# Reading x for the residual out of the accumulator tiles in the hop stage of a four-layer graph network

### Which function is being tuned?

```python
def spmm(edge_row, edge_col, edge_val, dense):
    msgs = edge_val[:, None] * dense[edge_col]
    return jax.ops.segment_sum(msgs, edge_row, num_segments=N_NODES)
# layer 0
h = jnp.maximum(_layernorm(x), 0.0)
support = h @ weight
h1 = spmm(src, dst, edge_weight, support)
h2 = spmm(src, dst, edge_weight, h1)
x = x + relu(hop_w[0] * h1 + hop_w[1] * h2 + h)
# layer 1 begins
h = jnp.maximum(_layernorm(x), 0.0)
# three layers: h @ W_self + mean over in-neighbours of h @ W_neigh + bias
```

### What does the change do?

SyncE loads x into `acc` in seven transfers of seven tiles (the last of six) and one of the last, partial tile. It issues them once the table has been stored from `acc` and VectorE has folded `acc` into `keep`. VectorE waits once for all eight ahead of the stage, and resid reads the tile of `acc` instead of `nx`; the stage's load step on SyncE is gone. GpSimd clears the tile behind resid as before.

```diff
+            sp.wait_ge(hop_table_out, 16)
+            sp.wait_ge(psem("S_w"), 1)
+            for t in range(0, TILES, OUT_TILES):
+                whole = min(OUT_TILES, N // P - t)
+                sp.dma_start(acc[:, t:t + whole, :], x[t * P:(t + whole) * P, :].rearrange("(t p) d -> p t d", p=P)
+                             ).then_inc(hop_x_in, 16)
+            sp.dma_start(acc[0:LAST_ROWS, TILES - 1, :], x[(TILES - 1) * P:N, :]).then_inc(hop_x_in, 16)
-            sp.wait_ge(added, GROUP + 2 * STEPS)
-
-            def load_x(t, i, b):
-                n = rows_of(t)
-                if not first(t):
-                    sp.wait_ge(HOP.v.sem, HOP.v.at("resid", t - 2))
-                sp.dma_start(nx[b][0:n, :], node_rows(x, t, n)).then_inc(HOP.load[b], 16)
...
-            walk_sp([("load", 3), ("x", 2), ("store", -2)], dict(load=load_x, x=put_x, store=put_table))
+            walk_sp([("x", 2), ("store", -2)], dict(x=put_x, store=put_table))
...
-                dve.wait_ge(HOP.load[b], 16 * i + 16)
-                nc.vector.scalar_tensor_tensor(wide(ny[b]), tile(keep, t), 0.0, wide(nx[b]), ALU.max, ALU.add
+                nc.vector.scalar_tensor_tensor(wide(ny[b]), tile(keep, t), 0.0, tile(acc, t), ALU.max, ALU.add
                                                ).then_inc(HOP.v.sem, 1)
+            dve.wait_ge(hop_x_in, 16 * (TILES // OUT_TILES + 1))
```

More of the change, by code:

```diff
@@ L319, in gnn @@
         hop_table_out = sem("hop_table_out")
+        hop_x_in = sem("hop_x_rows_in")
         groups_of = [-(-(CHUNK_GROUPS - k) // LAP) for k in range(LAP)]
```

### What did one profiled run look like?

How to read it: one execution, slowest core, us unless ns; L and a number is a source line. 1 busy time by engine, 2 the same in 40 slices (tenths; PEclk the granted TensorE clock), 3 DMA queues, 4 the chain that set the end, 5 groups by cost and what they waited for, 6 DMA issues and landing times. The chain is left out here.

```text
span 9327.8 us, 122876 instructions
## 1 busy us (share of the span) xinstructions
PE 5844.9 (63%) x21003; PEld 4265.4 (46%) x21004; DVE 5037.2 (54%) x10233; ACT 2185.0 (23%) x5885; POOL 5430.6 (58%) x5953
## 2 busy tenths in 40 slices
PE   6666665765666555556555566553556689976655
PEld 4444544553444444445444444442444444444444
DVE  7677776775444545554454445556444433334444
ACT  1444444332333410002000020001000034443332
POOL 0366665004777557775777757775777710027776
PEclk8777777998777788888887888886777799987777
DMA  1222223664333333333333333333333334333333
GB/s 37 79 86 86 86 82 120 189 191 137 105 105 105 115 119 105 105 105 100 105 105 105 106 98 105 105 105 111 104 105 105 105 128 136 135 123 105 105 105 116
DMA packets 570907, 1019.46 MB, mean 109 GB/s; under 512 B 107669, under 2 KB 395084, under 8 KB 570820
## 3 DMA queue, kind: packets, MB, share of 16 engines
q0 software_dynamic: 263648, 723.34, 25.8%
q1 hardware_dynamic: 295988, 288.31, 9.6%
q10 hardware_dynamic: 11184, 6.83, 0.3%
HBM read 757.50 MB, written 260.58 MB: 109 GB/s over the span
## 5 line engine op out<-in xcount | busy, mean ns | idle before, releaser
L1477 PE MATMUL ps_sum<-ring,onehot 128*128 x11648 | 3789.2, 493 | 2793.6 <-SPq L412 1361.7
L1477 PEld LDWEIGHTS ps_sum<-ring,onehot 128*128 128x128 f32 x11648 | 2876.3, 254 | 3706.0 <-issue 3148.4
L847 POOL DMA_INDIRECT ring<-table,stage x3920 | 3708.5, 946 | 1267.6 <-issue 1147.0
L1192 DVE TENSOR_TENSOR acc<-acc,ps_sum 128x256 f32 x4992 | 2098.3, 420 | 2623.8 <-PE ps_sum L1477 2011.3
L819 POOL DMA_INDIRECT by_src<-ring,stage x784 | 834.7, 1065 | 551.6 <-ACT stage L660 326.9
L1433 PE MATMUL ps_sum<-acc,keep 128*128 x1664 | 617.5, 551 | 473.7 <-DVE keep L1124 473.7
L847 POOL DMA_INDIRECT ring<-rel_table,stage x784 | 741.4, 946 | 281.2 <-issue 274.8
L1433 PEld LDWEIGHTS ps_sum<-acc,keep 128*128 128x128 f32 x1664 | 471.1, 290 | 603.3 <-issue 498.1
L631 ACT COPY stage<-D_idx 128x8 int32 (+1 forms) x294 | 57.2, 197 | 2826.0 <-PE ps_sum L1477 2824.5
L1379 PE MATMUL ps_sum<-ring,nhT 128*128 128x512 f32 x1568 | 711.1, 596 | 0.6
L862 POOL COPY acc<-zeros 128x256 f32 (+1 forms) x245 | 103.5, 423 | 1017.7 <-ACT nh L741 706.6
(11 more groups left out here) (185 smaller groups left out, 3849.3 us busy)
## 6 DMA issues: line engine op xcount, KB each, us to landing
ring<-by_src SPq DMA_DIRECT2D x98, 1056.0 KB, 5.3
rel_table<-onehot SPq DMA_DIRECT2D x392, 256.0 KB, 2.1
ring<-table,stage POOLq DMA_INDIRECT x3920, 2.7
table<-nt SPq DMA_DIRECT2D x196, 128.0 KB, 1.7
by_src<-ring,stage POOLq DMA_INDIRECT x784, 2.4
ring<-rel_table,stage POOLq DMA_INDIRECT x784, 2.7
nx<-in_x_dram SPq DMA_DIRECT2D x96, 128.0 KB, 2.1
hD<-nh SPq DMA_DIRECT2D x49, 128.0 KB, 1.7
```

Of the source, the lines that this page charges most:

```text
L847: nc.gpsimd.indirect_dma_start(out=ring[:, slot, 0:D], out_offset=None, in_=table, in_offset=bass.IndirectOffsetOnAxis(ap=stage[:, slot:sl ...
L1192: nc.vector.tensor_tensor(a, a, ps_sum[:, j:j + 1, :], ALU.add).then_inc(added, 1)
L1477: ins = nc.tensor.matmul(ps_sum[:, j:j + 1, :], onehot[:, GROUP * (k % 2) + j, :], ring[:, ds(slot, 1), 0:D], start=True, stop=True)
```

### What were the times without the change?

| what | us |
|---|---|
| median of 3 runs (lowest to highest) | 9323.82 (9323.41 to 9330.29) |
| the profiled execution | 9329.61 |
| its span | 9327.8 |
| VectorE busy in the span | 5037.2 |
| ScalarE busy | 2185.0 |
| TensorE busy (matmul) | 5844.9 |
| GpSimd busy | 5430.6 |
| 3205 to 3320, the hop stage: TensorE, VectorE, ScalarE, GpSimd busy | 72.90, 67.45, 72.35, 19.67 of 115 |
| 2000 to 2400, end of pass 0 and begin of pass 1: the same | 239.38, 246.81, 123.56, 152.84 of 400 |

### Did it help?

Run time stayed within half a per cent, down by 0.22%.

The changed kernel takes 9302.7 us (median of 14 runs, 9299.42 to 9308.73), the kernel before 9323.14 us (14 runs on the same chips, 9320.77 to 9330.29): 20.4 us less, ratio 0.9978 with a 95% interval of 0.9970 to 0.9985. The profiled execution took 9301.66 us, its span is 9299.9 us.

A forecast was written before the change was run, and what follows sets the result against it. The prediction took the hop stage as held by the residual addition's wait for x, with ScalarE's loop close behind. It summed 9323.8 - 18 + 3 to about 9309 us, between 9299 and 9322.

The forecast's parts named there:

- the sum: Whole kernel: 9323.8 - 18 + 3, about 9309 us; 18 us gained in the hop stage, 2 to 4 us lost in gathers.
- The chance for faster by over 0.2%: Whole time: faster by over 0.2% with chance 0.35, within 0.2% with 0.58, slower by over 0.2% with 0.07.
- the wait for the load: Hop stage, VectorE's residual addition: 40.9 us in 45 waits for x; removing it gives 48 x 0.33 = 16 us.
- ScalarE's loop: Hop stage: relu, TensorE's transposes, three ScalarE copies, next relu; 1.92 and 1.84 us, limiting the stage to about 1.9 us a tile.
- Pass 1 was charged 2 to 4 us: Start of the second half: loading 6.4 MB of x costs the gathers a tenth to a fifth of about 19.9 us.
- The start of the stage: Hop stage, ahead of the first residual addition: the first load's 2.1 us latency goes too, 2 us gained.
- The other limit: Hop stage: storing the residual through two buffers limits a tile at about half a store's latency plus an addition, under 1.9 us.

### Why the prediction had the sum nearly right and the mechanism incomplete

The time was forecast at 9309 us (9299 to 9322) and came out at 9302.7 us, 20.4 us faster instead of about 15 us. The chance for faster by over 0.2% had been put at 0.35; the median is 0.22% faster, with an interval of 0.15 to 0.30%.

**The main cause** of the 20.4 us is that the hop stage lost two limits that lay one close under the other: the wait of the residual addition for its tile of x, and a third issue a tile on SyncE. From first to last residual addition the stage went from 107.7 to 87.8 us. With the wait taken away and the issue kept (the old loads put back and awaited by no one) it took 100.3 us. With one issue taken away (the store of the sum left out) and the wait kept it took 104.9 us. With both gone it took 87.8 us, in the changed kernel and in one that still issued the loads, awaited by no one, and left out the store of the sum. 7.4 and 2.8 us by themselves, 19.9 us together: they don't add up, because each hid the other.

**The step that failed** is that the wait for the load was all that stood between 2.24 us a tile and ScalarE's loop at about 1.9. Between the two stood a limit of SyncE at 2.09 us a tile, which the prediction didn't see. It asked of SyncE's transfers only how long they take to land. With the loads put back on SyncE and nobody waiting for them, six issues and the turn of its loop filled 4.29 us for every two tiles, and the store of the sum came late enough for the residual addition to wait 30.0 us for it. Had the change only prefetched x and kept an issue by tile, it would by this run have brought about 7 us, and not the 16 us that the sum took for it. Here the sum was helped by luck: the change removes the issue along with the wait, and no term had counted the issue.

ScalarE's loop as the limit behind was right: 1.83 us a tile, relu to relu 1.84 us in the trace, with VectorE waiting for ScalarE 47 times. Its size was a little off. The forecast took about 1.9 us from intervals of 1.92 and 1.84 us, and so 16 us for the stage, which gave 19.9.

That SyncE's limit is the issue and not the traffic: with 1 KB in place of 128 KB in each of those unawaited loads the stage still took 96.7 us, and 48 issues of 278 ns against 354 ns make up the 3.6 us of difference. The Trainium skill, in "DMA: Bandwidth & Descriptors", section "Issuing engines are not separate DMA queues", says that starting DMAs from several engines at once saves only the sequencer's time to start them, "which is usually small relative to the DMA itself". The traces agree on the single transfer, 0.35 us to issue and 2.1 us to land. But the issues of one queue follow one another, 0.53 to 0.73 us apart within a round, while earlier transfers are still landing, and here the small part set the pace.

**Pass 1 was charged 2 to 4 us, and nothing of that shows at its end.** Pass 1 is the second hop's aggregation, ahead of the stage, during which the changed kernel loads x. That the eight transfers hold up the first gathers was right: the first group of gathered rows was scaled 16.1 us after the first gather, and 12.9 us after it in a kernel with the transfers left out. The mistake was to carry these 3 us through to the end of the pass. GpSimd starts a gather every 1.25 us (0.95 us and 0.30 us of issue) and waited for no free slot in either run; the last one came 979.7 us after the first with the load and 980.1 us without it. A delay at the head of this pass didn't reach its end while GpSimd kept its beat.

**The start of the stage was right in kind.** The first load's latency had been put at 2 us. The idle time ahead of the first residual addition fell from 2.11 us, until x had landed, to 0.53 us, which is 1.6 us. From the table's store to the first residual addition the difference is 2.3 us (1019.5 to 1017.2), and the rest is within what pass 1 varies by from trace to trace. In all, 19.9 + 2.3 us in the traces against 16 + 2 - 3 us in the sum: the stage and the charge missed on the same side. The traces' 22.2 us and the medians' 20.4 us agree within the interval, which reaches from 14 to 28 us.

**The other limit was judged rightly for this kernel.** Storing the sum through two buffers, put at under 1.9 us a tile, doesn't hold up the changed stage: its residual addition waits for no transfer. It waited for that store 41 times only where a third issue a tile on SyncE made it late.

What is read off the trace and was not tried: that shortening ScalarE's loop would now shorten the stage.

### What carries over to other kernels?

A wait for a transfer in a loop by tiles has two parts, how long the transfer takes to land and when its queue came to issue it. Write the issuing engine's order down over one round, with the distances between its issues, and compare their sum with the round: an engine whose issues fill the round is a limit, though it shows as no busy time. One large transfer in an earlier stage that has spare DMA time removes both parts. Here that stage went by GpSimd's beat, and the transfer cost nothing that showed at its end.

### What did the runs show of the hardware that was not expected?

With the old loads put back and awaited by no one, SyncE's issues stand 0.53 to 0.73 us apart within a round, though one is shown as 0.33 to 0.35 us long. The turn of the loop adds about half a microsecond (1.09 us there and 1.12 us in the kernel before, between the issues on either side). So three a tile make about 2.1 us, in a queue that shows almost no waits.

6.4 MB that SyncE loads while the gathers begin delayed the first eight of them by 3.1 us (16.07 against 12.94 us to their scaling), and left the beat of GpSimd's issuing at 1.25 us.

TensorE's granted clock over 3210 to 3285 us is 0.90 before and 1.00 after, which is 2.4 GHz throughout. Those stretches, first before, then after (us, busy time and instructions of PE, PEld, DVE, ACT and POOL, clock, DMA share, GB/s):

```profile
3210.00:3285.00 75.00, 51.68 (x200) 32.63 (x200) 46.20 (x170) 50.14 (x167) 13.36 (x34) 0.90 0.53 173
```

```profile
3210.00:3285.00 75.00, 58.60 (x247) 35.46 (x246) 56.28 (x205) 57.84 (x206) 16.12 (x41) 1.00 0.42 142
```

TensorE was busier after, 58.60 against 51.68 us of 75. The clock doesn't explain the gain: it was 0.97 in the run with the loads kept and unawaited, whose stage took 100.3 us, and 0.98 in the run with the same loads and no store of the sum, whose stage took 87.8 us.
